# One table's embedding rows of four tiles fetched by single-row transfers from SyncE instead of a GpSimd gather

## The diff under test

For tiles 3, 7, 11 and 15, GpSimd issues 25 gathers instead of 26. The last table's 128 rows of such a tile are fetched by SyncE, each with a transfer of its own (1 x 90 floats) whose address comes from a register. SyncE loads 16 row numbers into registers, issues 16 transfers, and does so at three places in each of the three turns ahead of the tile (3 + 3 + 2 groups). The row numbers come from a new input `catl` (the last table's indices, one tile to a partition), which SyncE loads in the prologue and VectorE turns into row numbers with five operations. The readers of those tiles wait on one more semaphore. Two small buffers are moved so that the indices share their space.

```diff
+    ROW_TILES = range(3, TILES, 4)
+    LOADS = 16
...
+        row_index = late[0:TILES, 0:PT].bitcast(i32)
...
         def rest_landed(t):
-            return 16 * (NT - NA) * (t // SLOTS + 1)
+            return sum(16 * (NT - NA - (u in ROW_TILES)) for u in range(t % SLOTS, t + 1, SLOTS))
+
+        def rows_landed(t):
+            return sum(16 * PT for u in range(t % SLOTS, t + 1, SLOTS) if u in ROW_TILES)
...
             sp.dma_start(raw[:, 1:TILES, :], cat[:, 1:TILES, :]).then_inc(s_raw[1], 16)
+            sp.dma_start(row_raw, catl).then_inc(s_raw[1], 16)
...
+            def single_rows(t, place):
+                u = next((u for u in ROW_TILES if 0 < u - t <= 3), None)
+                if u is None or LOADS * (3 * (t + 3 - u) + place) >= PT:
+                    return
+                i = LOADS * (3 * (t + 3 - u) + place)
+                if i == 0:
+                    if u < SLOTS:
+                        sp.wait_ge(s_rowix, 1)
+                    else:
+                        sp.wait_ge(s_yfill, turned(u - SLOTS))
+                _, at_rows = nc.values_load_multi_w_load_instructions(
+                    row_index[u:u + 1, i:i + LOADS], engines=[mybir.EngineType.SP], min_val=(NT - 1) * V,
+                    max_val=NT * V - 1, skip_runtime_bounds_check_because="VectorE has clamped them")
+                for r, row in enumerate(at_rows):
+                    sp.dma_start(nat[i + r:i + r + 1, u % SLOTS, (NT - 1) * E:NT * E],
+                                 table_rows[bass.ds(row, 1), :]).then_inc(s_rows[u % SLOTS], 16)
...
             for t in range(TILES):
                 if t < READS:
                     spill(t)
+                single_rows(t, 0)
                 u = t + 2
                 if SLOTS <= u < TILES:
                     sp.wait_ge(s_yfill, turned(u - SLOTS))
                     numerical(u)
+                single_rows(t, 1)
                 if READS <= t < READS + BACK:
                     turned_out(t)
                 if t:
                     h_out(t - 1)
+                single_rows(t, 2)
...
-                for f in range(NT):
+                for f in range(NT - 1 if t in ROW_TILES else NT):
                     nc.gpsimd.indirect_dma_start(
...
                     act.wait_ge(s_rest_in[s], rest_landed(t))
+                    if t in ROW_TILES:
+                        act.wait_ge(s_rows[s], rows_landed(t))
...
-                dve.wait_ge(s_raw[i], 16)
+                dve.wait_ge(s_raw[i], 16 * (i + 1))
...
+                if i == 1:
+                    v.tensor_copy(row_f, row_raw)
+                    link(v.tensor_scalar(row_wrap, row_raw, 0.0, float(V), ALU.is_lt, ALU.mult))
+                    link(v.tensor_tensor(row_f, row_f, row_wrap, ALU.add))
+                    link(v.tensor_scalar(row_f, row_f, 0.0, float(V - 1), ALU.max, ALU.min))
+                    v.tensor_scalar(row_index[:, :], row_f, float((NT - 1) * V), None, ALU.add).then_inc(s_rowix, 1)
```

More of the change, by code:

```diff
@@ L1, in wide_cross_mlp @@
-def wide_cross_mlp(nc, cat, num, table, vec, const, w1t, w2t, w3t, w3n, out):
+def wide_cross_mlp(nc, cat, num, table, vec, const, w1t, w2t, w3t, catl, w3n, out):
     from contextlib import ExitStack
@@ L37, in wide_cross_mlp @@
     SLOTS = 6
+    ROW_TILES = range(3, TILES, 4)
+    LOADS = 16
+    assert min(ROW_TILES) >= 2
     SHIFT = 4
@@ L129, in wide_cross_mlp @@
         held = [*(nat[:, 2 + i, :].bitcast(f16).rearrange("p (s k r) -> p s k r", s=2, k=KT) for i in range(BACK)), *xT]
+        late = sb("late", [PT, (M2 + M3) * N2 * BN])
+        h2_stats = late[:, 0:M2 * N2 * BN].rearrange("p (m i) -> p m i", m=M2)
+        h3_stats = late[:, M2 * N2 * BN:].rearrange("p (m i) -> p m i", m=M3)
+        row_index = late[0:TILES, 0:PT].bitcast(i32)
+        row_raw, row_f, row_wrap = (nat[0:TILES, SLOTS - 1, 3 * TILES * NT + j * PT:3 * TILES * NT + (j + 1) * PT]
+                                    for j in range(3))
+        row_raw = row_raw.bitcast(i32)
         vec_sb = sb("vec_sb", [PT, vec.shape[1]])
@@ L171, in wide_cross_mlp @@
         h1_stats = sb("h1_stats", [PT, M1, TILES * BN])
-        h2_stats = sb("h2_stats", [PT, M2, N2 * BN])
-        h3_stats = sb("h3_stats", [PT, M3, N2 * BN])
         mvy = sb("mvy", [PT, KT, 2])
@@ L239, in wide_cross_mlp @@
         s_dve = sem("s_dve")
-        s_index = sem("s_index")
+        s_index, s_rowix = sem("s_index"), sem("s_rowix")
+        s_rows = [sem(f"s_rows{s}") for s in range(SLOTS)]
         s_pad = sem("s_pad")
@@ L357, in spill @@
                 sp.wait_ge(s_rest_in[s], rest_landed(t))
+                if t in ROW_TILES:
+                    sp.wait_ge(s_rows[s], rows_landed(t))
                 sp.wait_ge(s_num[s], 16 * (t // SLOTS + 1))
@@ L1544 @@
         "w1t": weights(L0_rec_w1, twins=True), "w2t": weights(L0_rec_w2), "w3t": weights(L0_rec_w3),
+        "catl": np.ascontiguousarray(cat[:, nt - 1].reshape(-1, P)),
         "w3n": np.ascontiguousarray(np.asarray(L0_rec_w3).reshape(-1, P, L0_rec_w3.shape[1]).transpose(1, 0, 2)),
```

## What the kernel has to compute

```python
emb = emb_tables[jnp.arange(NT)[None, :], categorical_input]      # NT = 26, E = 90
x = jnp.concatenate([emb.reshape(emb.shape[0], -1), numerical_input], axis=1)   # 2048 x 2353
h = _bn(jax.nn.relu(x @ w1.T + b1), g1, be1)                      # 1024
h = _bn(jax.nn.relu(h @ w2.T + b2), g2, be2)                      # 512
h = h @ w3.T + b3                                                 # 256
xc = x
for i in range(3):
    s = xc @ cross_alphas[i]
    xc = xc * s[:, None] + cross_bias[i] + xc
z = _bn(jnp.concatenate([xc, h], axis=1), bn_g, bn_b)
return jax.nn.sigmoid(z @ wf.T + bf)
```

## Where the time went without the edit

| what | us |
|---|---|
| median of 3 runs (lowest, highest) | 689.08 (688.73, 689.91) |
| the profiled execution's own time, its span | 690.35, 688.2 |
| TensorE busy, of the span | 632.6 |
| GpSimd busy on the gathers, of 430.0 in all | 396.2 |
| gathers, first and last start | 4.3 and 526.0 |
| TensorE's weight loads waiting for gathers or squares: 340 to 380, 380 to 410, 410 to 440 | 1.1, 0.5, 2.1 |
| the same: 440 to 480, 480 to 515, 515 to 540 | 0, 1.6, 0.3 |
| mean granted TensorE clock, share of full: 386 to 420, 420 to 454, 454 to 488 | 1.00, 0.95, 1.00 |

### One profiled run, no edit

How to read it: one execution, slowest core, us unless ns; L and a number is a source line. 1 busy time by engine, 2 the same in 40 slices (tenths; PEclk the granted TensorE clock), 3 DMA queues, 4 the chain that set the end, 5 groups by cost and what they waited for, 6 DMA issues and landing times.

```text
span 688.2 us, 21697 instructions
## 1 busy us (share of the span) xinstructions
PE 632.6 (92%) x9486; PEld 569.5 (83%) x9486; DVE 472.7 (69%) x1354; ACT 306.1 (44%) x516; POOL 430.0 (62%) x439
## 2 busy tenths in 40 slices
PE   0059898999999999999999998999999999999997
PEld 0039898999999999999999998999999985544447
DVE  5779374748584765758485847466574788979894
ACT  0068462436533642653455255435543553434521
POOL 6777777777777777777777777777774000323360
PEclk9999998999999999999999999999999999999996
DMA  8963545454545546454544544445433058475730
GB/s 280 402 209 38 110 68 107 63 115 71 108 76 104 120 61 136 51 133 71 107 71 65 117 107 74 108 74 112 69 45 54 34 210 345 172 264 221 276 161 3
DMA packets 26082, 86.29 MB, mean 125 GB/s; under 512 B 10081, under 2 KB 10500, under 8 KB 21508
## 3 DMA queue, kind: packets, MB, share of 16 engines
q0 software_dynamic: 13312, 19.20, 25.2%
q1 hardware_dynamic: 12676, 65.72, 24.6%
HBM read 59.45 MB, written 25.43 MB: 123 GB/s over the span
## 4 chain that ended last, share of the span: by engine, by line
POOL 57%; PE 23%; issue 18%; DMA 1%; DVE 0%; SPq 0%; ACT 0%; DVEq 0%
POOL nat L446 57%; PE acc L1225 4%; PE acc L1226 4%; PE acc L1227 4%; PE tp L1225 2%; PE tp L1226 2%; PE tp L1227 2%; PE yb L1293 1%; DMA nat<-table,index 1%; PE tiny L1491 1%; PE yb L1226 1%; PE yb L1225 1%; PE yb L1227 1%; PE side L1256 0%; PE side L1255 0%
## 5 line engine op out<-in xcount | busy, mean ns | idle before, releaser
L446 POOL DMA_INDIRECT nat<-table,index x416 | 396.2, 952 | 129.5 <-issue 126.5
L1225 PE MATMUL acc<-xT_sb,arena 128*128 128x128 f16 x2304 | 406.8, 220 | 4.5 <-ACT arena L504 2.4
L1226 PE MATMUL acc<-xT_sb,arena 128*128 128x128 f16 x2304 | 406.8, 220 | 0.0
L1227 PE MATMUL acc<-xT_sb,arena 128*128 128x128 f16 x2304 | 406.7, 220 | 0.0
L1225 PEld LDWEIGHTS acc<-xT_sb,arena 128*128 128x128 f16 x2304 | 229.9, 100 | 6.1 <-DVE arena L782 3.7
L1226 PEld LDWEIGHTS acc<-xT_sb,arena 128*128 128x128 f16 x2304 | 227.0, 99 | 1.9
L1227 PEld LDWEIGHTS acc<-xT_sb,arena 128*128 128x128 f16 x2304 | 227.1, 99 | 0.0
L504 ACT ACTIVATE arena<-acc,vec_sb,iv_h 128x128 f32<-128x128 f32 x128 | 57.8, 457 | 166.2 <-PE acc L1305 166.1
L843 DVE SCALAR_TENSOR_TENSOR yb<-spread,vec_sb,yb 128x256 f32<-128x256 f32 x304 | 126.5, 481 | 5.5 <-PE yb L1293 2.4
L454 POOL TENSOR_TENSOR arena<-arena 128x512 f16<-128x512 f32 x16 | 26.5, 1658 | 107.9 <-ACT arena L644 107.9
L710 DVE TENSOR_SCALAR half<-tiny 128x1 int32<-128x1 int32 x32 | 5.0, 157 | 122.0 <-PE tiny L1311 101.0
(11 more groups left out here) (299 smaller groups left out, 887.5 us busy)
## 6 DMA issues: line engine op xcount, KB each, us to landing
x_spill<-nat SPq DMA_DIRECT2D x10, 1176.5 KB, 5.3
arena<-w1t SPq DMA_DIRECT2D x4, 2048.0 KB, 18.9
h_spill<-arena SPq DMA_DIRECT2D x16, 512.0 KB
nat<-table,index POOLq DMA_INDIRECT x416, 3.6
arena<-h_spill SPq DMA_DIRECT2D x3, 2048.0 KB, 8.4
xt_spill<-xT_sb SPq DMA_DIRECT2D x4, 1216.0 KB
nat<-xt_spill SPq DMA_DIRECT2D x4, 1216.0 KB, 6.9
w_raw<-x_spill SPq DMA_DIRECT2D x4, 1176.5 KB, 5.3
```

The lines of the kernel that those rows point to most:

```text
L446: nc.gpsimd.indirect_dma_start(nat[:, s, f * E:(f + 1) * E], None, table_rows, bass.IndirectOffsetOnAxis(ap=index[:, t, f:f + 1], axis=0), ...
L1225: mm(out, w(0), x(0), start=first, stop=False)
L1226: mm(out, w(0), x(1), start=False, stop=False)
L1227: return mm(out, w(1), x(0), start=False, stop=last)
```

## Measured

Change in run time: -0.48%.

| | before | after |
|---|---|---|
| median, us | 689.13 (5 runs, 688.73 to 689.91) | 685.79 (5 runs, 685.66 to 686.13) |
| the profiled execution's own time, its span | 690.35, 688.2 | 685.79, 683.7 |

The ratio is 0.9952, with a 95% interval of 0.994 to 0.9964: 3.3 us faster, between 2.5 and 4.1.

What follows compares the result with a forecast made beforehand. The prediction took GpSimd's gathers, 1.25 us apiece, to bound the kernel; three fewer ahead of tile 15's first 23 tables gain 3.7 us, with nothing added for SyncE or the prologue, giving 685.4 us, range 683.5 to 690.5.

Steps and rivals of the forecast that it cites:

- GpSimd sets the pace: Gathers on GpSimd: 416 issued back to back at 1.25 us apiece, with 57% of the chain of waits on that line.
- TensorE still meets the gate after the change: TensorE at tile 15's first 23 tables: it could be 7.3 us earlier, so it still meets their landing, 3.7 us earlier.
- Only the three gathers ahead of the gate count: Tile 15's first 23 tables: they land three gathers, 3.7 us, earlier, and that is the gain; the last tables 5.0 us.
- SyncE has room for the 512 issues: SyncE's idle time over three tile periods: 128 row issues per tile fit, with index loads, at up to about 0.6 us each.
- The way to slower: SyncE's rows at about 1.1 us: 128 take 141 us, about 130 free; time about 696 us; chance of slower 0.20.
- The prologue delays TensorE's start: Prologue: the catl load and five small VectorE operations delay TensorE's start by under 1 us, swallowed by 3.6 us left over.
- the slack: TensorE's margin: the 3.6 us left over beside the 3.7 us gain, claimed to swallow the prologue's delay.
- TensorE could be 7.3 us earlier: TensorE from near 363 us on: 5.6 us of waits plus about 1.7 us lost to a lower clock.

## Review

### Why the prediction was right

The main cause, shown: the kernel's end hung on the pace at which GpSimd issues the gathers, one after another at 1.25 us. In the traces of before and after, the chain of waits passes from GpSimd to TensorE at the same landing, that of the 23rd of 26 tables of the last tile (the gate), and GpSimd reached it three gathers sooner, 3 x 1.25 = 3.7 us. Measured were 3.3 us (2.5 to 4.1).

In three other traces the chain passes at a neighbour of this landing: at tile 14's last tables with SyncE's rows left out and with tile 15's last three gathers left out, at tile 15's last tables with all 416 gathers back. TensorE waits for these landings by some tenths of a us only (0.6, 0.5 and 0.4 us), so which of them comes last on the chain differs by execution. In all five traces the gate comes at 521.3 to 526.1 us and the span ends 161.9 to 163.0 us later.

- *GpSimd sets the pace, and TensorE still meets the gate after the change.* Right. In the changed kernel TensorE still waits for gathers, 1.4 us between 480 and 515 us and 0.2 at the last tile's gate, and the gathers' line holds 57% of the chain as before. With all 416 gathers back and SyncE's transfers, the prologue and the moved buffers kept, the time was 690.76 us against 690.24 for the kernel before on the same chip, and the gain was gone.
- *Only the three gathers ahead of the gate count, 3.7 us, and not four, 5.0 us.* Borne out. The measured 3.3 us has an interval of 2.5 to 4.1, which holds 3.7 and not 5.0. Leaving three gathers out behind the gate gave 1.0 us (0.3 to 1.6) and not 3.7; in its trace 1.2 us of the earlier landing had been won before 112 us, 400 us ahead of the gathers left out, and only 0.3 us came behind the gate. That what lies behind the gate counts for nothing is not quite so: with all 416 gathers back TensorE waited 0.4 us for the squares of the last tables. In the traces of before and after, GpSimd takes 409.52 and 405.81 us from its 85th gather to the gate's: 3.71 us apart.
- *SyncE has room for the 512 issues at up to 0.6 us each, register loads included.* Right in the conclusion, with less to spare than the 0.32 us of its other issues suggested. A row took 0.40 to 0.43 us, and with its group's register loads 0.49 to 0.62; over all 128 rows of tile 11 it was 0.54. The rows replaced waiting: SyncE's wait to store the hidden layer fell from 261.5 to 122.7 us, that for gathers before a raw store from 122.8 to 42.1. Tile 15's last row was issued 21 us before its reader came. With the rows left out altogether the kernel took 686.49 us, 3.75 us less than before, a gain that these runs cannot tell from the 3.3.
- *The way to slower: a row costs 1.1 us, so tile 15's rows come too late.* Did not come: in the stretches shown a row took 0.62 us at most, loads included.
- *The prologue delays TensorE's start by under 1 us, which the slack swallows.* The figure had no row behind it. The start was not delayed: the first layer's first matmul was at 51.65 us after and at 52.12 before. Later TensorE was 0.8 us behind all the same (the store of the hidden layer at 135.91 us for 135.13, with a granted clock of 0.83 for 0.86 between 80 and 114 us), and the slack did swallow that.
- *TensorE could be 7.3 us earlier.* This term was too small for the run that tried it. With nine gathers fewer (11.2 us) the time fell by 9.0 us (7.7 to 10.3), and TensorE then waited for nothing between 340 and 540 us. The 7.3 was the sum of the idle time and the lower clock since the first wait near 363 us, read from one execution. In that execution TensorE was already 1.35 us further back than in the run with nine fewer: the store of the hidden layer is at 135.13 us against 133.78, and the granted clock between 80 and 114 us was 0.86 against 0.90. No gather was left out ahead of tile 6's last, at about 234 us, so this part belongs to the executions and not to the change. In a kernel paced by GpSimd no wait shows such lost time. 7.3 and 1.35 make 8.65; what the rest is, was not settled. It did not matter for the sum here, since 3.7 is less than 7.3.

The Trainium skill, "DMA: Bandwidth & Descriptors", section "Issuing engine by pattern", assigns indirect transfers to GpSimd. Here single rows with an address from a register went out from SyncE, at 0.40 to 0.43 us for one row, its register load not counted, where GpSimd takes 1.25 us for 128; here it paid, as SyncE had been waiting and GpSimd had not. The same page, section "Issuing engines are not separate DMA queues", says that spreading transfers over engines saves only the issuing time. The traces agree: the shares of the 16 DMA engines for GpSimd's and SyncE's queues were 25.2% and 24.6% of the span before and 25.1% each after, and the 3.71 us between the traces are three of GpSimd's issues.

Open: the kernel with three gathers left out behind the gate had a median 1.0 us lower, of which its trace puts 0.3 behind the gate; whether the rest is chance of GpSimd's start, or the wait for the last tables that is gone with them, was not tried.

### What to carry to other kernels

Find the landing at which the last stage is let go, and count the work issued ahead of it: work that the same engine does behind it is worth less, here 1.0 us (0.3 to 1.6) for gathers of 3.7. Where the waiting engine follows closely, the last landing can be another one from execution to execution. A transfer issued on an engine that sits in waits can cost some forty times as much for each row (0.41 us against 1.25 / 128 = 0.01 us) and still pay, as long as it fits between that engine's waits and lands before its reader. The idle time of an engine that is paced by another can understate what it could win (here 7.3 us by the trace, 9.0 measured); a run with the pacing work taken out measures it.

### What the runs showed of the hardware

- A one-row transfer with its address in a register: three instructions of 37, 29 and 228 ns at the median, 0.40 to 0.43 us a row in all. The load of 16 addresses from SBUF into registers ahead of them took 1.26 us at the median of 32, between 1.16 and 2.97.
- A gather of 128 rows on GpSimd is 0.94 us and 0.30 us to the next, steady from 110 us on. In the first 110 us a few are stretched to between 1.0 and 1.8 us, nine of the first 82 in the trace before, the longest 1.79 us at 42 us. With a start that differs by 0.4 us, this put the 85th gather anywhere from 111.4 to 112.8 us in the six traces, and with it, in a kernel paced by GpSimd, the end.
- From the 85th gather on the pace was one of two: 1.2483 to 1.2486 us a gather before, after, and with tile 15's last three left out, and 1.2508 in the other three traces, with SyncE's rows in one of them and without in two, so the rows are not what sets it. Over 328 gathers that is 0.7 us. What does was not found.
